# Two expert mixtures: blocks of one expert each, with padding, against 32 gapless blocks and 39 passes

## What was changed

The picks are sorted by expert without padding, so there are 32 blocks of 128 slots. A block may hold slots of several experts. There are 39 passes (32 + 7), each of one expert over one block; tables computed on VectorE say, for each pass, the expert, the place of its features in a ring of 16 transposed blocks (read with a register), and the output block. A pass adds its output, multiplied with a 0 or 1 for each slot, to the block's sum in SBUF. Pass i works on some block between i-7 and i, so the scatter of block k waits for pass k+7. The `turn_step` list says in which step a block is transposed. The first 16 gathers are issued first, then the scatter of block k and the gather of block 16+k by turns. Three matmuls without use (`keep_busy`) stand ahead of the passes.

```diff
-NBLK = (2 * NTOK + NE * (P - 1)) // P
-NBUF, QBUF = 3, 6
+NSLOT = 2 * NTOK // P
+NPASS = NSLOT + NE - 1
+NBUF, QBUF, XBUF = 3, 6, 16
...
+        turn_step = [k - 2 - min(5, max(k - 2, 0) // 4) for k in range(NSLOT)]
+        turns = lambda s: [k for k in range(NSLOT) if turn_step[k] == s]
...
+        def keep_busy():
+
+            for _ in range(3):
+                pe.matmul(ps[:, 4, :], ident[:], hT[:, 0:CH], start=True, stop=True)
+
+        def tensor_step(s):
+            for k in turns(s):
+                gathered(pe, k)
+                past_block(pe, s_x, k - 2)
+                pe.transpose(ps[:, TURN_BANK[k % 2], 0:P], in_q[:, k % QBUF, 0:D], ident[:]).then_inc(s_tr, 1)
+            i = s + 1
+            if inside(i):
+                r = at_index(pe, x_at, i, XBUF)
+                past_block(pe, s_x, min(i, NSLOT - 1))
...
-                        m = pe.matmul(ps[:, 2 * (k % 2) + n, fs], own[:, k % 2, n, fs], xT[:, k % NBUF, :],
+                        m = pe.matmul(ps[:, 2 * (i % 2) + n, fs], own[:, i % 2, n, fs], xr[:, bass.ds(r, 1), :],
...
+            i = s
+            if inside(i):
+                if i < NT:
+                    dv.memset(y_all[:, NT + i, :], 0.0).then_inc(*v_step.up())
+                    at_zero.append(v_step.now())
+                b = at_index(dv, y_at, i, NSLOT)
+                past_pass(dv, s_dn, i)
+                past_pass(dv, s_y, i - 1)
+                dv.wait_ge(*at_zero[-1])
+                y_ = y_all[:, bass.ds(b, 1), :].rearrange("p b d -> p (b d)")
+                dv.scalar_tensor_tensor(y_, ps[:, 7, 0:D], mask[:, 0, i:i + 1], y_, ALU.mult, ALU.add).then_inc(s_y, 1)
...
         def gpsimd_blocks():
-            gp.wait_ge(rt_tables, 2 * (nth + 1))
+
+            gp.wait_ge(rt_tables, 2 * nth + 1)
             gp.wait_ge(moe_filled, 16)
             gp.wait_ge(h_put, 16 * NCH * (nth + 1))
-            for s in range(NBLK + QBUF - 1):
...
+            def gather(k):
+                past_block(gp, s_tr, k - QBUF)
+                gp.indirect_dma_start(in_q[:, k % QBUF, :], None, h_rows,
+                                      bass.IndirectOffsetOnAxis(ap=tok_i[:, k:k + 1], axis=0)).then_inc(s_in[k % QBUF], 16)
+
+            def scatter(k):
+                past_pass(gp, s_y, k + NE - 1)
+                gp.indirect_dma_start(ysum, bass.IndirectOffsetOnAxis(ap=row_i[:, k:k + 1], axis=0),
+                                      y_all[:, k, :], None, bounds_check=2 * NTOK - 1, oob_is_err=False).then_inc(s_out, 16)
+
+            for k in range(NT):
+                gather(k)
+            gp.wait_ge(rt_tables, 2 * (nth + 1))
+            for k in range(NSLOT):
+                scatter(k)
+                if NT + k < NSLOT:
+                    gather(NT + k)
```

More of the change, by code:

```diff
@@ L97, in _program @@
     w = {}
-    late = ("w_f2_in", "w_f2_up", "w_f2_out", "c_f2_zero", "c_f2_iota", "c_f2_ids", "c_f2_block")
+    late = ("w_f2_in", "w_f2_up", "w_f2_out", "c_f2_zero", "c_f2_iota", "c_f2_ids", "c_f2_pass")
     for name in A:
@@ L2241, in _program @@
     s_in = [sem(f"moe_in{j}") for j in range(QBUF)]
-    s_out = [sem(f"moe_out{j}") for j in range(NBUF)]
+    s_out = sem("moe_out")
     s_tr, s_x, s_up, s_act, s_gated = sem("moe_tr"), sem("moe_x"), sem("moe_up"), sem("moe_act"), sem("moe_gated")
@@ L2256, in experts @@
         rows = sb(tag + "rows", [P, 2, NT, D], ctx=ctx)
+        y_all = rows[:].rearrange("p k t d -> p (k t) d")
+        xr = hT[:].rearrange("p (z n) -> p z n", z=XBUF)
         in_q = sb(tag + "inq", [P, QBUF, D], ctx=ctx)
-        xT = sb(tag + "xT", [P, NBUF, P], ctx=ctx)
         hid = sb(tag + "hid", [P, NBUF, FE], ctx=ctx)
-        yb = sb(tag + "yb", [P, NBUF, D], ctx=ctx)
         top8 = sb(tag + "top", [P, NT, NE], ctx=ctx)
@@ L2270, in experts @@
         cnt = sb(tag + "cnt", [P, 3, NE], ctx=ctx)
-        blk = sb(tag + "blk", [P, 4, NE], ctx=ctx)
-        base = sb(tag + "base", [P, 2, NE], ctx=ctx)
-        cmp_ = sb(tag + "cmp", [1, NBLK, NE], ctx=ctx)
-        ofb = sb(tag + "ofb", [1, NBLK], ctx=ctx)
+        ones = sb(tag + "ones", [P, NE], ctx=ctx)
+        cum = sb(tag + "cum", [P, NE], ctx=ctx)
+        edge = sb(tag + "edge", [P, 2, NE], ctx=ctx)
+        ends = sb(tag + "ends", [P, NE], ctx=ctx)
+        jump = sb(tag + "jump", [P, 3, NE - 1], ctx=ctx)
+        base = sb(tag + "base", [P, 2, NE], ctx=ctx)
+        past_end = sb(tag + "pend", [P, NPASS, NE - 1], ctx=ctx)
+        jumps = sb(tag + "jumps", [P, 2, NPASS, NE - 1], ctx=ctx)
+        ofp = sb(tag + "ofp", [P, 4, NPASS], ctx=ctx)
+        block_f = sb(tag + "blockf", [P, NPASS], ctx=ctx)
+        mask = sb(tag + "mask", [P, 2, NPASS], ctx=ctx)
         slot = sb(tag + "slotf", [P, 2, NT], ctx=ctx)
-        owner = sb(tag + "owner", [1, NBLK], I32, ctx=ctx)
+        owner = sb(tag + "owner", [1, NPASS], I32, ctx=ctx)
+        x_at = sb(tag + "xat", [1, NPASS], I32, ctx=ctx)
+        y_at = sb(tag + "yat", [1, NPASS], I32, ctx=ctx)
         sblk = sb(tag + "sblk", [P, 2, NT], ctx=ctx)
@@ L2279, in experts @@
         off = sb(tag + "soff", [P, 2, NT], BF16, ctx=ctx)
-        in_blk = sb(tag + "inblk", [P, 2, NT, NBLK], BF16, ctx=ctx)
-        at_blk = sb(tag + "atblk", [P, 2, NT, 2, NBLK], BF16, ctx=ctx)
+        in_blk = sb(tag + "inblk", [P, 2, NT, NSLOT], BF16, ctx=ctx)
+        at_blk = sb(tag + "atblk", [P, 2, NT, 2, NSLOT], BF16, ctx=ctx)
         shared = sb(tag + "shared", [P, 4 * FE], ctx=ctx)
         own = shared[:].rearrange("p (z n f) -> p z n f", z=2, n=2)
[L2284 to L2289, removed]
+        ids = sb(tag + "idsf", [P, 2, NSLOT], ctx=ctx)
+        row = sb(tag + "row", [P, NSLOT], ctx=ctx)
+        tok = sb(tag + "tok", [P, NSLOT], ctx=ctx)
+        tmp = sb(tag + "tmp", [P, NSLOT], ctx=ctx)
+        row_i = sb(tag + "rowi", [P, NSLOT], I32, ctx=ctx)
+        tok_i = sb(tag + "toki", [P, NSLOT], I32, ctx=ctx)
         at_off = shared[:].bitcast(BF16).rearrange("p (k t n) -> p k t n", k=2, t=NT)
@@ L2344, in vector_slots @@
             dv.tensor_tensor(cnt[:, 2, :], cnt[:, 0, :], cnt[:, 1, :], ALU.add).then_inc(*v_step.up())
[L2345 to L2348, removed]
+            at_count = v_step.now()
             if capacity:
                 dv.scalar_tensor_tensor(kept[:], rank, float(capacity), oh[:], ALU.is_le, ALU.mult).then_inc(*v_step.up())
-            dv.wait_ge(*at_blocks)
-            dv.tensor_scalar(blk[:, 0, :], blk[:, 0, :], ROUND, None, ALU.add).then_inc(*v_step.up())
+            dv.wait_ge(*at_count)
+            dv.tensor_tensor_scan(cum[:], ones[:], cnt[:, 2, :], 0.0, ALU.mult, ALU.add).then_inc(*v_step.up())
             dv.wait_ge(*v_step.now())
[L2354 to L2361, removed]
+            dv.scalar_tensor_tensor(base[:, 0, :], cum[:], float(P), cnt[:, 2, :], ALU.add, ALU.subtract).then_inc(*v_step.up())
             dv.wait_ge(*v_step.now())
@@ L2369, in vector_slots, with vector_passes @@
             dv.tensor_reduce(slot[:], pos[:].rearrange("p k e t -> p k t e"), AX_X, ALU.add).then_inc(*v_step.up())
[L2371 to L2376, removed]
+        def vector_passes():
+            wide = [P, NPASS, NE - 1]
+            dv.tensor_scalar(edge[:, 0, :], base[:, 0, :], 1.0 / P, -1.5 + 0.5 / P, ALU.mult, ALU.add)
+            dv.tensor_scalar(edge[:, 1, :], cum[:], 1.0 / P, (P - 1) / P - 0.5 + 0.5 / P,
+                             ALU.mult, ALU.add).then_inc(*v_step.up())
@@ L2377, in vector_owner @@
             dv.wait_ge(*v_step.now())
-            dv.tensor_reduce(ofb[:], cmp_[:], AX_X, ALU.add).then_inc(*v_step.up())
+            dv.tensor_scalar(edge[:], edge[:], ROUND, None, ALU.add).then_inc(*v_step.up())
             dv.wait_ge(*v_step.now())
-            dv.tensor_scalar(ofb[:], ofb[:], float(NE - 1), None, ALU.min).then_inc(*v_step.up())
+            dv.tensor_scalar(edge[:], edge[:], ROUND, None, ALU.subtract).then_inc(*v_step.up())
             dv.wait_ge(*v_step.now())
-            dv.tensor_copy(owner[:], ofb[:]).then_inc(rt_owner, 1)
+            dv.tensor_tensor(ends[:], edge[:, 1, :], edge[:, 0, :], ALU.subtract).then_inc(*v_step.up())
@@ new lines, in vector_passes @@
+            dv.tensor_tensor(jump[:, 0, :], edge[:, 1, 0:NE - 1], edge[:, 0, 1:], ALU.subtract).then_inc(*v_step.up())
+            dv.wait_ge(*v_step.now())
+            dv.tensor_tensor_scan(ends[:], ones[:], ends[:], 0.0, ALU.mult, ALU.add).then_inc(*v_step.up())
+            dv.wait_ge(*v_step.now())
+            dv.tensor_tensor(past_end[:], ends[:, 0:NE - 1].unsqueeze(1).to_broadcast(wide),
+                             w["c_f2_pass"][:].unsqueeze(2).to_broadcast(wide), ALU.is_le).then_inc(*v_step.up())
@@ new lines, in vector_passes @@
+            at_past = v_step.now()
+            dv.wait_ge(*at_past)
+            dv.tensor_reduce(ofp[:, 0], past_end[:], AX_X, ALU.add).then_inc(*v_step.up())
+            at_owner = v_step.now()
```

(167 more changed lines are left out.)

19 lines of the change are left out of this document (9 added, 10 removed).

## The program it belongs to

```python
N, TOP_K, E, D, F = 2048, 2, 8, 128, 512
top_k_probs, top_k_idx = jax.lax.top_k(softmax(x_flat @ gate_w.T), TOP_K)
for k in range(TOP_K):
    eid, ew = top_k_idx[:, k], top_k_probs[:, k]
    ...
    valid = pos < capacity
    disp = zeros((E, capacity, D)).at[eid, pos_c].add(where(valid[:, None], x_flat, 0.0))
    gate = silu(einsum('ecd,efd->ecf', disp, wi_gate))
    up = einsum('ecd,efd->ecf', disp, wi_up)
    expert_out = einsum('ecf,edf->ecd', gate * up, wo)
    out = out + where(valid[:, None], ew[:, None] * expert_out[eid, pos_c], 0.0)
```

## Where the time went without the edit

| | |
|---|---|
| time, median of 3 runs | 1311.03 us (1309.76 to 1315.52) |
| the profiled execution: its own time, its span | 1307.54 us, 1306.3 us |
| mixture of layer 2, first transpose to the end of the last output matmul | 890.6 to 1002.4 us |
| mixture of layer 3, first transpose to the last copy out of PSUM | 1181.7 to 1281.9 us |
| busy over the span: PE, DVE, ACT, POOL | 71%, 71%, 42%, 44% |
| indirect DMAs, gathers and scatters | 78 and 78 |
| their busy time on POOL | 76.5 and 79.5 us |

### Profiler output for the unedited kernel

The page is one execution under the profiler, slowest core; times in us unless marked ns, Lnnn a source line. Parts: engine busy times, 40 slices in busy tenths (PEclk is TensorE's granted clock), DMA queues, the critical chain, the costliest instruction groups (busy, mean ns, idle before and its releaser), DMA issues.

```text
span 1306.3 us, 17789 instructions
## 1 busy us (share of the span) xinstructions
PE 931.2 (71%) x5129; PEld 555.1 (42%) x5129; DVE 931.0 (71%) x1754; ACT 553.9 (42%) x1091; POOL 577.9 (44%) x579
## 2 busy tenths in 40 slices
PE   6866786888466676479999999857996440257882
PEld 5322233333335553233344433247996220246772
DVE  7968999999899737587777776164443999982233
ACT  3265564566033243405666667624553211023332
POOL 2016996899340223411111111125774657326774
PEclk9878998999777897858999999868998665568996
DMA  8000000000000200512122220051112000001113
GB/s 283 0 0 1 0 1 1 1 1 1 0 1 1 99 31 0 127 45 36 38 38 38 38 38 2 1 225 36 47 47 63 21 1 1 0 33 41 46 48 108
DMA packets 29439, 50.32 MB, mean 39 GB/s; under 512 B 8354, under 2 KB 16048, under 8 KB 28322
## 3 DMA queue, kind: packets, MB, share of 16 engines
q1 hardware_dynamic: 23202, 37.79, 10.3%
q0 software_dynamic: 4992, 9.28, 2.7%
q10 hardware_dynamic: 1152, 2.10, 0.4%
HBM read 38.50 MB, written 13.50 MB: 40 GB/s over the span
## 4 chain that ended last, share of the span: by engine, by line
PE 40%; DVE 32%; issue 11%; POOL 6%; DMA 6%; ACT 3%; SPq 1%; DVEq 0%; ACTq 0%; POOLq 0%
PE ps L2547 7%; PE ps L1686 6%; PE ps L1671 5%; PE ps L1623 5%; PE ps L2556 4%; POOL sb_gs L840 4%; DVE sb_hs L711 3%; DMA sb_f_inq<-moe_h,sb_f_toki 3%; DVE sb_xn L165 2%; DVE sb_l_mxp L1800 2%; PE ps L1627 1%; DVE sb_stats L142 1%; PE ps L455 1%; DVE sb_l_pr L2141 1%; DVE sb_l_pr L2158 1%
## 5 line engine op out<-in xcount | busy, mean ns | idle before, releaser
L1800 DVE TENSOR_REDUCE sb_l_mxp<-ps 128x2 f32<-128x1024 f32 (+3 forms) x152 | 173.8, 1166 | 59.9 <-PE ps L1623 57.4
L840 POOL TENSOR_TENSOR sb_gs<-sb_hs,sb_xp 128x512 f32<-128x512 f32 x128 | 161.5, 1280 | 33.6 <-DVE sb_hs L711 28.1
L1743 ACT ACTIVATE sb_l_pT<-ps 128x512 f32<-128x512 f32 (+3 forms) x256 | 113.2, 506 | 95.8 <-PE ps L1671 93.3
L556 PE MATMUL ps<-sb_gs,sb_ident 128*128 128x512 f32 x256 | 134.4, 607 | 1.7 <-POOL sb_gs L840 1.4
L2547 PE MATMUL ps<-sb_f_xT,sb_f_shared 128*128 128x128 f32 x936 | 120.7, 280 | 0.0
L2547 PEld LDWEIGHTS ps<-sb_f_xT,sb_f_shared 128*128 128x128 f32 x936 | 114.1, 197 | 0.0
L2612 POOL DMA_INDIRECT moe_y<-sb_f_yb,sb_f_rowi x78 | 79.5, 1019 | 46.6 <-issue 25.9
L801 ACT ACTIVATE sb_xp<-ps 128x512 f32<-128x512 f32 x96 | 57.2, 596 | 86.4 <-POOL sb_gs L840 61.5
L2607 POOL DMA_INDIRECT sb_f_inq<-moe_h,sb_f_toki x78 | 76.5, 981 | 39.0 <-issue 19.8
L2556 PE MATMUL ps<-sb_sw_f_out,sb_f_hid 128*128 x624 | 85.5, 280 | 1.6 <-DVE sb_f_yb L2598 1.6
L1623 PE MATMUL ps<-sb_l_qk 72*128 72x128 bf16 (+3 forms) x432 | 80.2, 308 | 4.2 <-DVE sb_l_mxp L1800 3.5
(11 more groups left out here) (379 smaller groups left out, 2071.9 us busy)
## 6 DMA issues: line engine op xcount, KB each, us to landing
sb_sw_f_in<-w_f_in SPq DMA_DIRECT2D x2, 2048.0 KB, 10.4
sb_sw_f_out<-w_f_out SPq DMA_DIRECT2D x2, 2048.0 KB, 14.2
sb_l_qk<-spill SPq DMA_DIRECT2D x18, 192.0 KB
sb_l_qk<-spill SPq DMA_DIRECT2D x54, 64.0 KB
spill<-sb_l_parts SPq DMA_DIRECT2D x12, 256.0 KB, 4.1
moe_y<-c_f_zero SPq DMA_DIRECT2D x1, 2048.0 KB, 9.3
sb_sw_f_up<-w_f_up SPq DMA_DIRECT2D x1, 2048.0 KB, 11.8
moe_h<-sb_f_rows SPq DMA_DIRECT2D x8, 256.0 KB, 5.9
```

What stands on the lines that cost most here:

```text
L556: pe.matmul(ps[:, 4 + e * CPB + hf, :], ident[:], gs[:, p % SL, :], start=False, stop=n == DS - 1).then_inc(acc, 1)
L840: gp.tensor_tensor(gs[:, q % SL, :], hs[:, q % SL, :], cs[:, k % 2, hf * CH:(hf + 1) * CH], ALU.mult).then_inc(times_c, 1)
L1743: ac.activation(pT[e % 3][:, h, 0:width], ps[:, 4 + n_bank % 3, 0:width], ACT.Exp, scale=L2_SCALE).then_inc(exped, 1)
L1800: dv.tensor_reduce(dst, src, AX_X, ALU.max).then_inc(max_out, 1)
```

## Timing with the edit

The kernel now needs 3.8% more time.

The changed kernel took 1358.96 us (median of 9 runs, 1354.78 to 1370.76) against 1310.24 us (10 runs, 1307.16 to 1315.52) for the kernel before: a ratio of 1.0377, 95% interval 1.0349 to 1.0406, so 3.8% slower. (The ratios here are worked out from all the runs, so they differ a little from the ratios of the medians.) The range of 1296 to 1334 us did not hold it.

What follows compares the result with a forecast made beforehand. TensorE was taken to pace layer 2, GpSimd's queue and gather landings layer 3, with a new loop holding passes in both. 1311 + 12 (layer 2) - 4 (layer 3) - 2 (start) = 1317 us, range 1296 to 1334.

Steps and rivals of the forecast that it cites:

- The matmuls of 39 passes stay: Both layers: both kernels make 39 passes, so the change removes no matmuls, only 14 gathers, 14 scatters and 14 transposes.
- seven transposes in layer 2 are worth 1 us: Layer 2, where TensorE was said to set the pace: dropping seven transposes was put at 1 us.
- A new loop: Both layers, from block 22 on: pass k+9 cannot end before pass k+7, for ten passes (14 to 24).
- The cycle's length: Two passes held by scatter, landing, transpose, matmuls and sum: 6.5 to 7.8 us in layer 3, 8.0 in layer 2.
- The last term: Layer 3's two-pass cycle: transpose, input and output matmuls and sum together, put at 2.6 us.
- The scatter's term: Layer 3's two-pass cycle: the scatter on GpSimd, put at 1.4 us.
- Idle TensorE might also lose its clock.: TensorE, idle in the stalls, might run at a lower clock, pushing the time up; no size given.
- Layer 3 saves 4 us, layer 2 loses 12 us: Layer 3: 90 us against 94 between first and last result; layer 2: fifteen passes in 54 us rather than 42.
- the mild form of the loop: Passes before the ten held ones: a milder wait of the same kind was expected, without a size of its own.
- At TensorE's pace layer 3 would save over 20 us: Layer 3 at 1.93 us of matmuls a pass instead of 2.6: over 20 us, most expected lost again.
- 2 us back at the start: Start: keep-busy matmuls and a shorter slot chain, less the longer pass tables, give about 2 us back.
- The rival at 1294 us: Short stalls, layer 3 held by 64 issues, about 83 us, layer 2 losing nothing: 1294 us; faster outcome given 0.27.

## Looking back

### Why the prediction was wrong in size, and right about the loop

The main cause of the measured 3.8% is a closed loop across GpSimd, the DMA queue and TensorE. In GpSimd's queue the gather of block 16+k stands behind the scatter of block k, and that scatter waits for pass k+7. From block 22 on, TensorE's queue wants block 16+k transposed in step k+9, so it stands still until scatter, gather and landing have gone by. In these stalls TensorE's clock falls, which makes the loop longer still. The numbers that show it: with 22 gathers issued ahead of the first scatter instead of 16, and nothing else changed, the kernel took 1304.67 us instead of 1358.96; with the transposes moved back to step k-2 instead, 1305.61 us. Both are the time of the kernel before within the uncertainty (1308.49 us beside them). In the two layers' passes the loop cost 26.1 us (142.8 less 116.7) and 25.5 us (119.2 less 93.7). With matmuls without use in the stalls, which held the clock, 10.2 us of these 51.6 came back.

Point by point:

- **The matmuls of 39 passes stay, and seven transposes in layer 2 are worth 1 us.** Right as to the work. But with the loop opened by 22 early gathers, layer 2's passes still took 116.7 us against 112.1 before. Most of that, 4.0 us, is the register that TensorE now loads in each pass for the place of its features (112.7 us without it).
- **A new loop: two passes per cycle, from about pass 14 to 24.** Right. The trace shows it at 934 to 994 us in layer 2 and from 1242 to 1303 us in layer 3, and it went when either of its ends was opened, by earlier gathers or by later transposes.
- **The cycle's length: 6.5 to 7.8 us in layer 3, middle 7.1, and 8.0 in layer 2.** This is the step that failed: a term of the sum was mis-sized. Measured were 9.88 and 10.41 us, beyond even the upper bound of 7.8. The forecast had counted 1.4 us for the scatter, 2.5 to 3.8 us for the landing, and 2.6 us for transpose, matmuls and sum. The landing was well placed (2.5 to 2.6 us). The last term was the wrong one: it measured 5.2 us in layer 3. Input and output matmuls took 2.07 + 1.72 us in it where 0.90 + 1.03 had been counted; with the clock held by matmuls without use they took 1.15 + 0.93 us, so 1.7 us of the excess is the lower clock. Another 0.5 us is the loading of the register, which delays the input matmuls behind a wait to 0.84 us after the transpose's start, where the kernel before shows 0.33 us. The scatter's term was short too: 0.74 us passed between the end of GpSimd's wait and its scatter, of which 0.1 had been counted.
- **"Idle TensorE might also lose its clock."** It had been named, but not priced: it had no place in the sum. The granted clock was 0.86 and 0.81 in the two loops, and work without use in the stalls gave back 11.6 us of the kernel's time (1347.41 us) and took one cycle of layer 3 to 8.35 us. The Trainium skill, "TensorE: Matmul & The Clock Gate", section "HAM oscillation — how this bites in real kernels", describes a loop in which each wait for a DMA throttles the array again, so that every tile starts cold. The trace of layer 3's loop agrees from its second wait on: the eight input matmuls behind the next four waits took 2.07, 2.07, 1.91 and 1.42 us. Those of the passes that followed without a wait behind the second and third of these took 0.90 and 0.89 us.
- **Layer 3 saves 4 us, layer 2 loses 12 us.** Layer 3's passes lost 19.0 us and layer 2's 30.7 us. By its count of TensorE instructions the stretch of layer 2 in the loop held about 12 passes and took 59.6 us, that of layer 3 about 15 and 61.3 us; the forecast had put fifteen passes at 54 and 46 us. In layer 3 the mild form of the loop was dearer too: GpSimd entered it with gathers and scatters in arrears, and the chain of waits runs from 1249.8 to 1258.1 us through three gathers and three scatters, one after another, before the gather of the block that TensorE waits for starts.
- **At TensorE's pace layer 3 would save over 20 us; about 1.93 us a pass.** Not reached even without the loop: 93.7 us against 100.2. The pass of layer 3 became 2.28 us, because TensorE loads a register in each pass. With that load and the address from it taken out on top of the 22 gathers, a pass took 1.90 us, the passes 82.5 us, which is 17.7 us less than before, and the kernel 1293.22 us. This price had been put at nothing, without a reason. Even then a wait is left: from 1227.4 to 1239.8 us the chain runs through GpSimd's scatters and gathers.
- **2 us back at the start.** Between the last sum ahead of layer 2's mixture and its first transpose the changed kernel took 34.7 us against 32.6, so it lost 2.1 us there. From layer 2's last sum to layer 3's first transpose it was 1.1 us faster.
- **The rival at 1294 us: gathers land in time, and GpSimd's 64 issues hold layer 3 at 83 us.** Made to land in time the gathers gave 1304.67 us, because the register load had no place in the rival either. Without it the kernel took 1293.22 us and layer 3's passes 82.5 us. That this meets the rival's figures is in part luck: for most of these passes the chain runs through TensorE at 1.9 to 2.0 us a pass, and not through GpSimd's issues.

So what the change could have saved went to two places. One is the loop, 51.6 us over both layers, a part of it by the lower clock. The other is the register load: 11.5 us by the times of the kernels, 15.2 us (4.0 and 11.2) in the passes of the profiled executions. What is left, fewer gathers and scatters, about pays for the register load alone.

What stays open is how the 51.6 us part exactly. At least 10.2 us are the clock, but no run held the clock without adding work, and none took the register load out while the loop stood.

### What to carry to other kernels

Here GpSimd's queue held a gather, which feeds TensorE, behind a scatter, which waits for TensorE. In such a case write down for each block which pass the scatter waits for and in which step the gathered block is wanted; the distance in passes times the pass time must exceed the whole round trip, with every queue and wait in it, or the engines wait for each other in turn. Here two passes, 4.6 us at 2.28 us each, stood against a round trip of 8.4 us even with the clock held. Opening the loop at one end is enough, and it may cost one number (16 gathers to 22). And price what a more flexible kernel does in every pass, such as loading a register for an operand's place, before its savings are counted: here it took back as much as fewer transfers gave.

### What the runs showed of the hardware that had not been expected

- Eight 128x128 matmuls whose moving operand (the features) is found through a register took 1.15 us behind a gap of 0.12 us, and 0.90 us where no gap stood ahead of them, the same as with a fixed place (0.89 us). What cost was the loading of the register in TensorE's queue, 0.30 us and 0.15 us of register arithmetic: it made the gap, and the first matmul behind a gap does not overlap with the one before it. In layer 2, with sixteen matmuls a pass, the stage grew by 4.0 us over 39 passes, in layer 3 by 11.2 us.
- Where TensorE had waited for a gather, the input matmuls came 0.84 to 0.90 us after the transpose's start in nine of the ten stalls of the changed kernel (1.12 us in the other), with the register load between them, and by the chain of waits 0.33 us after it without that load.
- When GpSimd's scatter had waited for a sum, 0.74 us passed between the end of the wait and the start of the instruction; where it hadn't waited, the gap between two indirect DMAs was 0.30 us.
- An indirect gather occupies GpSimd for 0.97 us, and its data landed 2.4 to 4.6 us after its start by the view of its line, median 2.5. The Trainium skill, "DMA: Bandwidth & Descriptors", section "Anatomy of one DMA — SWDGE (gpsimd) path", puts a fixed cost of about 2 us on each such transfer. The landings measured here are of that order, somewhat longer.
- Matmuls without use in a stall made the kernel faster by 11.6 us where they fitted into it (1358.96 to 1347.41 us), and slower by 14.1 us where they didn't.
